# A two-layer block on one core: where the expert blocks of a chunk stand among the convolution's steps

## The chip, the core and the metric

The kernel runs on one core of one Trainium2 chip. The metric is the device time of one execution in microseconds. The core has a matrix engine (PE, with its weight load PEld), a vector engine (DVE), a scalar engine (ACT), GpSimd (POOL) and a sync engine (SP). Here POOL and SP issue all DMA transfers, POOL those with a list of row numbers (gathers and scatters), SP the plain ones.

## What is computed

The input is 4 images of 256 channels by 64 x 64 pixels, float32. First comes a deformable 3 x 3 convolution on the channel-normalised image, then a mixture of 8 experts of which each token takes 2:

```python
def reference(x, ...):
    # deformable convolution: each pixel and tap reads 4 neighbours at a learned offset
    pout = conv2d(ln_c(x), p_weight, p_bias)          # 27 numbers a pixel: 18 offsets, 9 masks
    sampled = bilinear(ln_c(x), base + offset) * sigmoid(mask)
    x = x + einsum('bckhw,ock->bohw', sampled, weight) + bias
    # mixture of experts on every pixel's token t of 256 numbers
    t = to_tokens(x); n = ln_t(t)
    rw, re = top_k(softmax(n @ router_w.T), 2)        # then rw / rw.sum()
    y = n
    for e in range(8):
        y = y + combine[:, e] * (gelu(n @ w1[e] + b1[e]) @ w2[e] + b2[e])
    return from_tokens(t + y)
```

## The kernel before

**Groups and iterations.** The 16,384 pixels are 32 groups of 512 (`GT`), each of 4 tiles of 128. One main loop (`iterate(body)`, iterations 8 to 51) is written out for every engine. In iteration i, group i is loaded and normalised (A), group i-2 gets its offsets (P), group i-8 is convolved (B), group i-9 is normalised and routed (M), and group i-10 has its tokens written to their experts' rows in DRAM (R). B runs in iterations 8 to 39, A up to 31, P up to 33.

**Steps.** An iteration has 18 steps (`PAIRS`), j = 0 to 17, two samples (tile, tap) each. For a step with B, POOL issues two gathers (`patch<-patch_table`, line 601, 128 rows of 4 KB each) into a ring of 8 buffers, ACT scales the first corner (line 691), DVE adds the other three (line 914, 6 instructions), PE transposes the pair (line 1196), ACT copies it (`sampT<-ps_t`, line 698, once a step) and PE multiplies it with the weights (line 1220). A gather waits until DVE is through with the sample 8 before it.

**Chunks and blocks.** The groups form 10 chunks (`CHUNKS`: 3, 4, 4, 4, 4, 4, 3, 2, 2, 2 groups). When a chunk's last group is at R, the iteration also lists its blocks (`list_blocks` on DVE, a chain of small operations that is spread over the blends of steps 2 to 5) and POOL writes 4 fillings (line 561). This happens in iterations 12, 16, 20, 24, 28, 32, 35, 37, 39 and 41; they are called **listing iterations** here. A chunk of n groups has 8n + 7 blocks (`BLOCKS`) of 128 tokens of one expert: 31 or 39, later 31 and 23, 326 in all. A block costs a load `zin<-z_rows` (SP, 136 KB), two transposes (line 1231, `take_block`), a copy of the expert's weights (ACT, line 717), four matmuls (line 1240, `hidden_block`), gelu (ACT, line 733), two matmuls with the second weights (line 1263, `result_block`, one step later), a DVE sum (line 948, four steps later) and a store `y_rows<-yout` (SP, 128 KB, five steps later). The trace shows each of these float32 matmuls as two records.

**Joins.** When all blocks of a chunk are stored, its groups are joined, one per iteration: 8 gathers `ygot<-y_rows` (POOL, line 575, between the gathers of steps 0 to 8), 8 DVE operations (lines 1070 and 1073), and in steps 1, 3 and 5 of the next iteration PE's lines 1324, 1332 and 1335 and the copy to `outT`. POOL's line 554, 8 scatters of R, stands between the gathers of steps 9 to 17.

**The order.** All of it is fixed when the program is written. `plan()` gives each block b a step `BEGINS[b]`, counted over all iterations, and each group an iteration `JOINS`. The phases (`FETCH`, `HIDDEN`, `RESULT`, `SUMMED`, `STORED`) are offsets from `BEGINS[b]`. A chunk may begin at step 0 of the iteration behind its listing iteration, and its blocks then take the steps that are 0 or 1 modulo 3: 12 in an iteration, until they are all placed. From iteration 40 on (no convolution) a block begins only every third step.

| iterations | 12 | 13 to 16 | 17 to 20 | 21 to 24 | 25 to 28 | 29 to 32 | 33 to 39 | 40 to 48 | 49 |
|---|---|---|---|---|---|---|---|---|---|
| blocks | 0 | 12, 12, 7, 0 | 12, 12, 12, 3 | 12, 12, 12, 3 | 12, 12, 12, 3 | 12, 12, 12, 3 | 12 each | 6 each | 1 |

Joins stand in iterations 16 to 18, 21 to 47, 49 and 50.

Of the kernel before, what the change touches and what calls it, by code (L numbers as in the profile page):

```python
# [25 lines left out]
PAIRS = SAMP // 2  # L26
# [8 lines left out]
LAG_P, LAG_X, LAG_B, LAG_M, LAG_R = 2, 7, 8, 9, 10  # L35
# [7 lines left out]
CHUNKS = (3, 4, 4, 4, 4, 4, 3, 2, 2, 2)  # L43
TOP = 2
SLOTS = TOP * TILES
BLOCKS = [SLOTS * n + E - 1 for n in CHUNKS]
# [3 lines left out]
FIRST = [sum(CHUNKS[:c]) for c in range(len(CHUNKS) + 1)]  # L50
# [37 lines left out]
def plan():  # L88


    begins, joins, step = [], [], -1
    last_b = FIRST[-1] + LAG_B
    for c, n in enumerate(CHUNKS):
        ready = (FIRST[c] + n - 1 + LAG_R + 1) * PAIRS
        for _ in range(BLOCKS[c]):
            step = max(step + 1, ready)
            while step % 3 == 2 if step // PAIRS < last_b else step % 3:
                step += 1
            begins.append(step)
        done = (step + (9 if step // PAIRS < last_b else 0) + PAIRS - 1) // PAIRS  # L100
        for _ in range(n):
            joins.append(max(done, joins[-1] + 1 if joins else 0))
    return begins, joins


BEGINS, JOINS = plan()


# [1293 lines left out]
```

## Time and profile before

| | |
|---|---|
| median of 3 runs | 2953.13 us (2950.73 to 2955.36) |
| the profiled execution | 2944.54 us, its span 2942.7 us |
| mean granted PE clock | 0.961 of 2.4 GHz |
| PE busy, weight load busy | 2543.9 us (86%), 2060.5 us (70%) |
| DVE, ACT, POOL busy | 2139.5 us (73%), 1484.7 us (50%), 1913.2 us (65%) |
| DMA | 868.08 MB, mean 295 GB/s |
| of these the gathers of samples | 1152 transfers of 512 KB |

The profiled execution lies 8.6 us below the median. Busy shares are averages over the span; PE's is that of pipelined, modelled instructions. What matters here is how long each iteration takes, and an iteration is read from the start of its first `sampT<-ps_t` copy on ACT (line 698) to that of the next iteration. Iteration 8 begins so at 111.3 us, iteration 13 at 451.4 us, iteration 33 at 2159.8 us, and the last convolution ends at 2713.1 us.

### The profile page before, as it was taken

How to read it: one execution, taken by the hardware profiler on the slowest of the kernel's cores; microseconds unless marked ns; L12 is line 12 of the kernel's file. 1: busy time of each engine (PE TensorE's matmuls, PEld its weight loads, DVE VectorE, ACT ScalarE, POOL GpSimd, SP SyncE). 2: the span in 40 equal slices, each digit the busy share in tenths (PEclk: the TensorE clock that was granted, in tenths of full speed). 3: DMA queues.
4: the chain of work that ended last, by engine and by line, in shares of the span. 5: the costliest groups of instructions: out<-in, count | busy, mean ns of one | idle time of the engine just before them, and what ended most of it. 6: DMA issues, size and time to landing. Idle time of an engine off the chain costs nothing.

```text
span 2942.7 us, 52851 instructions
## 1 busy us (share of the span) xinstructions
PE 2543.9 (86%) x14164; PEld 2060.5 (70%) x14164; DVE 2139.5 (73%) x6795; ACT 1484.7 (50%) x3547; POOL 1913.2 (65%) x1842
## 2 busy tenths in 40 slices
PE   5788878998799987999899998999889989999796
PEld 3466666776577775777677776777767777778564
DVE  4788886778777786787877778777877877777332
ACT  3454445554355544555455554555445555555453
POOL 2567776558766557666766667666777777775642
PEclk8899999999899999999999999999999999999897
DMA  5998988888988888999898889888899899997553
GB/s 166 347 342 325 332 283 303 293 300 276 327 312 306 292 281 302 318 321 314 298 314 313 305 312 332 312 306 304 293 316 317 311 338 322 339 326 242 175 183 103
DMA packets 344283, 868.08 MB, mean 295 GB/s; under 512 B 45869, under 2 KB 162741, under 8 KB 343865
## 3 DMA queue, kind: packets, MB, share of 16 engines
q0 software_dynamic: 193664, 684.44, 65.9%
q1 hardware_dynamic: 150328, 180.28, 18.6%
q8 instruction: 121, 1.98, 0.3%
q14 instruction: 170, 1.38, 0.1%
HBM read 723.90 MB, written 140.65 MB: 294 GB/s over the span
## 4 chain that ended last, share of the span: by engine, by line
PE 57%; DVE 13%; issue 9%; DMA 8%; POOL 7%; ACT 5%; ACTq 1%; SPq 0%; DVEq 0%; POOLq 0%
PE ps_conv L1220 19%; PE ps_y L1263 9%; PE ps_f L1240 9%; DVE samp L914 7%; DMA patch<-patch_table,idx_ring 7%; PE ps_m L1153 5%; POOL patch L601 5%; PE ps_t L1196 4%; PE ps_f L1231 2%; PE ps_n L1335 2%; ACT samp L691 2%; PE ps_n L1298 1%; POOL z_rows L554 1%; ACT hT L733 1%; DVE yout L948 1%
## 5 line engine op out<-in xcount | busy, mean ns | idle before, releaser
L914 DVE SCALAR_TENSOR_TENSOR samp<-patch,w_ring,samp 128x256 f32<-128x256 f32 x3456 | 1504.2, 478 | 415.4 <-ACT samp L691 411.8
L601 POOL DMA_INDIRECT patch<-patch_table,idx_ring x1152 | 1213.9, 1054 | 673.5 <-DVE samp L914 413.2
L1220 PE MATMUL ps_conv<-convw,sampT 128*128 128x256 f32 x4608 | 1139.7, 389 | 101.7 <-ACT sampT L698 101.4
L1220 PEld LDWEIGHTS ps_conv<-convw,sampT 128*128 128x128 f32 x4608 | 849.3, 195 | 211.6 <-ACT sampT L698 118.0
L691 ACT ACTIVATE samp<-patch,w_ring 128x256 f32<-128x256 f32 x1152 | 542.8, 512 | 335.9 <-DMA patch<-patch_table,idx_ring 317.1
L698 ACT COPY sampT<-ps_t 128x512 f32<-128x512 f32 x576 | 337.2, 585 | 336.6 <-PE ps_t L1196 334.2
L1263 PE MATMUL ps_y<-w2s,hT 128*128 x1304 | 347.2, 389 | 86.5 <-DVE yout L948 85.1
L1196 PE MATMUL ps_t<-ident,samp 128*128 128x128 f32 x2304 | 360.2, 280 | 39.1 <-DVE samp L914 39.0
L575 POOL DMA_INDIRECT ygot<-y_rows,yslot x256 | 278.4, 1088 | 155.5 <-DMA y_rows<-yout 79.6
L733 ACT ACTIVATE hT<-ps_f,b1s 128x128 f32<-128x128 f32 x596 | 186.8, 363 | 379.7 <-PE ps_f L1240 379.3
L1240 PE MATMUL ps_f<-zinT,w1e 128*128 128x128 f32 x2384 | 328.8, 281 | 52.0 <-ACT zinT L726 50.6
L1240 PEld LDWEIGHTS ps_f<-zinT,w1e 128*128 128x128 f32 x2384 | 301.1, 193 | 96.9 <-ACT zinT L726 90.5
L1196 PEld LDWEIGHTS ps_t<-ident,samp 128*128 128x128 f32 x2304 | 279.5, 145 | 116.8 <-DVE samp L914 53.9
L1263 PEld LDWEIGHTS ps_y<-w2s,hT 128*128 128x128 f32 x1304 | 237.7, 192 | 148.7 <-issue 122.0
L554 POOL DMA_INDIRECT z_rows<-z,slot x256 | 280.5, 1096 | 83.8 <-issue 76.7
L948 DVE SCALAR_TENSOR_TENSOR yout<-zin,ps_y 128x256 f32<-128x256 f32 x326 | 153.5, 471 | 103.0 <-PE ps_y L1263 102.9
L717 ACT COPY w1e<-w1s 128x512 f32 x326 | 205.2, 629 | 14.4 <-issue 14.0
L1153 PE MATMUL ps_m<-chan,offw 128*96 128x512 f32 x384 | 176.5, 599 | 0.0
L1231 PE MATMUL ps_f<-ident,zin 128*128 128x128 f32 x596 | 119.4, 283 | 37.0 <-ACT hT L733 34.8
L726 ACT COPY zinT<-ps_f 128x256 f32<-128x256 f32 x298 | 109.5, 367 | 15.8 <-PE ps_f L1231 14.9
L1231 PEld LDWEIGHTS ps_f<-ident,zin 128*128 128x128 f32 x596 | 70.1, 143 | 67.3 <-issue 64.9
L1153 PEld LDWEIGHTS ps_m<-chan,offw 128*96 128x96 f32 x384 | 62.6, 167 | 75.1 <-issue 72.6
(158 smaller groups left out, 1982.7 us busy)
## 6 DMA issues: line engine op xcount, KB each, us to landing
zin<-z_rows SPq DMA_DIRECT2D x326, 136.0 KB
y_rows<-yout SPq DMA_DIRECT2D x326, 128.0 KB
patch_table<-xt SPq DMA_DIRECT2D x96, 256.0 KB
patch<-patch_table,idx_ring POOLq DMA_INDIRECT x1152, 6.4
xb<-xg SPq DMA_DIRECT2D x34, 512.0 KB, 7.0
out<-outT SPq DMA_DIRECT2D x32, 512.0 KB
xa<-xg SPq DMA_DIRECT2D x26, 512.0 KB, 9.8
patch_table<-acc SPq DMA_DIRECT2D x16, 256.0 KB
```

The source lines that it names most:

```text
L554: nc.gpsimd.indirect_dma_start(z_rows, bass.IndirectOffsetOnAxis(slot[:, r, choice, t:t + 1], 0), z[:, r % 2, t], None).then_inc(s_scat[r ...
L575: nc.gpsimd.indirect_dma_start(ygot[:, choice, t], None, y_rows[c], bass.IndirectOffsetOnAxis(yslot[:, o, choice, t:t + 1], 0)).then_inc(s ...
L601: nc.gpsimd.indirect_dma_start(patch[:, n % GRING], None, table, bass.IndirectOffsetOnAxis(idx_ring[:, g % RING, s:s + 1], 0)).then_inc(s_ ...
L691: nc.scalar.activation(samp[:, n % SRING], patch[:, n % GRING, 0:C], ACT.Copy, scale=w_ring[:, gg % RING, 0, s:s + 1]).then_inc(s_first, 1)
L698: nc.scalar.copy(sampT[:, j % TRING], ps_t[j % 2][:]).then_inc(s_sampT, 1)
L914: ins = nc.vector.scalar_tensor_tensor(samp[:, n % SRING], src, w_ring[:, g % RING, c, s:s + 1], samp[:, n % SRING], ALU.mult, ALU.add)
L1153: ins = nc.tensor.matmul(ps_m[0:96], offw[:, cc, ky].rearrange("p x o -> p (x o)"), src, start=(n == 0), stop=(n == 5))
L1196: ins = nc.tensor.transpose(ps_t[j % 2][:, h, cc], samp[:, (2 * j + h) % SRING, cc * PT:(cc + 1) * PT], ident[:])
L1220: ins = nc.tensor.matmul(dst, sampT[:, j % TRING, h, cc], convw[:, k, cc], start=False, stop=(k == TAPS - 1 and cc == CC - 1), skip_group_ ...
L1231: ins = nc.tensor.transpose(block_bank(b)[:, 0, cc], zin[:, b % ZRING, cc * PT:(cc + 1) * PT], ident[:])
L1240: ins = nc.tensor.matmul(block_bank(b)[:, 1, fc], w1e[:, b % WRING, cc, fc * PT:(fc + 1) * PT], zinT[:, b % WRING, cc], start=(cc == 0), s ...
L1263: ins = nc.tensor.matmul(ps_y[:], hT[:, b % HRING, fc], w2s[:, bass.ds(e, 1), fc].rearrange("p o c -> p (o c)"), start=(fc == 0), stop=(fc ...
```

## The change

`plan()` no longer puts a chunk's blocks as early as it can, but spreads them evenly, with a spacing `gap`, over the steps until the next chunk is listed, no closer than 1.5 steps. The rule that left every third step free is dropped while there is convolution.

```diff
-    begins, joins, step = [], [], -1
+    begins, joins, step, at = [], [], -1, 0.0
     last_b = FIRST[-1] + LAG_B
+    ready = [(FIRST[c + 1] + LAG_R) * PAIRS for c in range(len(CHUNKS))] + [0]
     for c, n in enumerate(CHUNKS):
-        ready = (FIRST[c] + n - 1 + LAG_R + 1) * PAIRS
+        at = max(at, ready[c])
+        gap = max(1.5, (ready[c + 1] - at) / BLOCKS[c])
         for _ in range(BLOCKS[c]):
-            step = max(step + 1, ready)
-            while step % 3 == 2 if step // PAIRS < last_b else step % 3:
+            step = max(step + 1, int(at))
+            while step // PAIRS >= last_b and step % 3:
                 step += 1
+            at = max(at, step) + gap
             begins.append(step)
```

The plan of the changed kernel:

| iterations | 12 | 13 to 16 | 17 to 20 | 21 to 24 | 25 to 28 | 29 to 32 | 33 to 39 | 40 to 48 | 49 |
|---|---|---|---|---|---|---|---|---|---|
| blocks | 0 | 8, 8, 8, 7 | 10, 10, 10, 9 | 10, 10, 10, 9 | 10, 10, 10, 9 | 10, 10, 10, 9 | 12 each | 6 each | 1 |

Joins now stand in iterations 18 to 20 and 22 to 50. From iteration 33 on every block has the step that it had; the joins of groups 0 to 2 stand two iterations later and those of groups 3 to 29 one later; groups 30 and 31 keep theirs. No instruction of any engine is added or dropped but a few loads of row numbers.

Three places of the new order. **PE, iteration 24**, from the join's second part at step 5 to step 8 (line numbers of the changed file are 3 higher). Before:

```order
L1332 MATMUL ps_n<-ident,acc 128x128 x4
L1335 MATMUL ps_n<-combT,b2s 128x512
L1196 MATMUL ps_t<-ident,samp 128x128 x4
L1220 MATMUL ps_conv<-convw,sampT 128x256 x4
L1196 MATMUL ps_t<-ident,samp 128x128 x4
L1220 MATMUL ps_conv<-convw,sampT 128x256 x4
```

The same place of the changed kernel:

```order
L1335 MATMUL ps_n<-ident,acc 128x128 x4
L1338 MATMUL ps_n<-combT,b2s 128x512
L1199 MATMUL ps_t<-ident,samp 128x128 x4
L1234 MATMUL ps_f<-ident,zin 128x128 x2
L1223 MATMUL ps_conv<-convw,sampT 128x256 x4
L1266 ISA
L1266 MATMUL ps_y<-w2s,hT 128x256
L1266 ISA
L1266 MATMUL ps_y<-w2s,hT 128x256
L1243 MATMUL ps_f<-zinT,w1e 128x128 x4
L1199 MATMUL ps_t<-ident,samp 128x128 x4
L1223 MATMUL ps_conv<-convw,sampT 128x256 x4
```

Steps 6 and 7 held the convolution alone; now one block is taken and multiplied in step 6, between the same transposes and convolutions. **POOL, the first join of all.** Before, in iteration 16, it followed the scatters of iteration 15:

```order
L554 DMA z_rows<-z,slot 150272x272
L601 DMA patch<-patch_table,idx_ring 128x1024 x2
L575 DMA ygot<-y_rows,yslot 128x256
L601 DMA patch<-patch_table,idx_ring 128x1024 x2
L575 DMA ygot<-y_rows,yslot 128x256
```

The same rows stand in the changed program two iterations later, in iteration 18, behind the scatters of iteration 17:

```order
L557 DMA z_rows<-z,slot 150272x272
L604 DMA patch<-patch_table,idx_ring 128x1024 x2
L578 DMA ygot<-y_rows,yslot 128x256
L604 DMA patch<-patch_table,idx_ring 128x1024 x2
L578 DMA ygot<-y_rows,yslot 128x256
```

So iteration 16, which also lists a chunk, has no join any more. **PE, iteration 49**, where the last of all blocks is multiplied. Before:

```order
L1240 MATMUL ps_f<-zinT,w1e 128x128 x4
L1263 ISA
L1263 MATMUL ps_y<-w2s,hT 128x256
L1263 ISA
L1263 MATMUL ps_y<-w2s,hT 128x256
L1240 MATMUL ps_t<-zinT,w1e 128x128 x4
```

And of the changed kernel:

```order
L1243 MATMUL ps_f<-zinT,w1e 128x128 x4
L1327 MATMUL ps_n<-ident,comb 8x128 x4
L1266 ISA
L1266 MATMUL ps_y<-w2s,hT 128x256
L1266 ISA
L1266 MATMUL ps_y<-w2s,hT 128x256
L1335 MATMUL ps_n<-ident,acc 128x128 x4
L1338 MATMUL ps_n<-combT,b2s 128x512
L1243 MATMUL ps_t<-zinT,w1e 128x128 x4
```

The PE work of a join (of group 29, formerly in iteration 48) now stands among the last blocks.

## Rows read from the trace of the kernel before

**Rows 1.** Windows, one row per iteration (12 to 16, 20, 22, 24, 25, 28, 32, 34, 35).

```profile
core 0: us, PE busy (x) PEld busy (x) DVE busy (x) ACT busy (x) POOL busy (x), PEclk, DMA share, GB/s
...
371.80:451.40 79.60, 58.15 (x286) 45.77 (x284) 62.23 (x212) 31.99 (x68) 58.17 (x54) 0.90 0.82 290
451.40:541.20 89.80, 79.02 (x453) 65.90 (x452) 64.37 (x203) 48.30 (x119) 52.36 (x50) 0.95 0.86 304
541.20:626.10 84.90, 77.25 (x454) 64.30 (x452) 62.29 (x198) 46.30 (x116) 49.88 (x49) 1.00 0.87 300
626.10:703.30 77.20, 68.45 (x390) 56.53 (x388) 58.33 (x190) 39.53 (x95) 51.81 (x48) 0.98 0.84 282
703.30:793.20 89.90, 64.56 (x280) 49.64 (x279) 68.17 (x223) 32.44 (x69) 71.22 (x66) 0.83 0.85 295
...
1052.60:1136.30 83.70, 61.87 (x328) 49.88 (x326) 62.04 (x206) 35.59 (x80) 58.06 (x56) 0.94 0.83 283
...
1223.70:1310.10 86.40, 80.42 (x470) 66.19 (x468) 65.72 (x206) 47.88 (x118) 57.70 (x57) 1.00 0.90 312
...
1396.80:1475.60 78.80, 65.22 (x344) 51.71 (x342) 64.21 (x213) 37.05 (x83) 57.45 (x57) 0.96 0.88 303
1475.60:1565.20 89.60, 82.13 (x470) 67.70 (x468) 67.41 (x211) 48.27 (x118) 59.97 (x60) 0.97 0.91 321
...
1738.20:1820.60 82.40, 67.05 (x344) 52.17 (x342) 65.31 (x216) 37.00 (x83) 61.79 (x60) 0.94 0.87 304
...
2080.20:2159.80 79.60, 62.69 (x328) 49.03 (x326) 62.75 (x204) 34.45 (x77) 58.55 (x57) 0.96 0.87 295
...
2243.70:2322.10 78.40, 72.38 (x438) 62.32 (x436) 60.74 (x180) 43.72 (x108) 58.26 (x56) 1.00 0.92 323
2322.10:2403.50 81.40, 73.20 (x438) 62.23 (x436) 63.14 (x191) 44.17 (x108) 62.71 (x58) 1.00 0.93 328
```

**Rows 2.** Timeline of ACT in iteration 22: the copies of steps 0, 6 and 9.

```profile
1223.70 0.58 ACT L698 COPY sampT<-ps_t 128x512 f32<-128x512 f32 x1 [5.00 <-PE ps_t L1196]
...
1256.39 0.58 ACT L698 COPY sampT<-ps_t 128x512 f32<-128x512 f32 x1
...
1268.44 0.59 ACT L698 COPY sampT<-ps_t 128x512 f32<-128x512 f32 x1
```

**Rows 3.** Timeline of ACT in iteration 24: copies of steps 6 and 9.

```profile
1428.76 0.58 ACT L698 COPY sampT<-ps_t 128x512 f32<-128x512 f32 x1
...
1435.74 0.59 ACT L698 COPY sampT<-ps_t 128x512 f32<-128x512 f32 x1
```

**Rows 4.** Timeline of PE in iteration 22, steps 5 to 7: join and block.

```profile
1254.65 1.12 PE L1335 MATMUL ps_n<-combT,b2s 8*128 8x512 f32 x2
...
1256.19 0.38 PE L1231 MATMUL ps_f<-ident,zin 128*128 128x128 f32 x2
...
1258.14 1.11 PE L1240 MATMUL ps_f<-zinT,w1e 128*128 128x128 f32 x8
...
1262.14 1.03 PE L1263 MATMUL ps_y<-w2s,hT 128*128 x4
```

**Rows 5.** Waits in iteration 22 (engine, line, released by: us, times, longest).

```profile
POOL patch L601 <- DVE samp L914: 16.1, 11, 4.0
```

**Rows 6.** Waits in iteration 24, same columns.

```profile
ACT samp L691 <- DMA patch<-patch_table,idx_ring: 19.7, 15, 5.1
```

**Rows 7.** The page's costliest groups: POOL's gathers of samples (mean ns after the busy time).

```profile
L601 POOL DMA_INDIRECT patch<-patch_table,idx_ring x1152 | 1213.9, 1054 | 673.5 <-DVE samp L914 413.2
```

**Rows 8.** Timeline of POOL around the first join.

```profile
687.62 4.40 POOL L575 DMA_INDIRECT ygot<-y_rows,yslot  x1 [0.83 <-issue]
...
720.03 7.17 POOL L548 TENSOR_TENSOR rs_b<-ve_b,minus_half 128x4 f32<-128x4 f32 x1
```

**Rows 9.** The page's GB/s in 40 slices of the span.

```profile
GB/s 166 347 342 325 332 283 303 293 300 276 327 312 306 292 281 302 318 321 314 298 314 313 305 312 332 312 306 304 293 316 317 311 338 322 339 326 242 175 183 103
```

**Rows 10.** Timeline of POOL: the first gather of the last two joins.

```profile
2908.77 0.94 POOL L575 DMA_INDIRECT ygot<-y_rows,yslot  x1 [40.82 <-DMA y_rows<-yout]
```

## The prediction, made before the changed kernel was run

> **What bounds the kernel now.** The place of the change is the stretch of iterations 13 to 32, so I first cut the span into iterations and read one row of busy times, clock and DMA rate for each. An iteration with 12 blocks and a join takes 86.4 us (the row at 1223.70 [rows 1]), and this repeats: 26 and 27 take 86.5 each (1565.20 to 1738.20, halved), 29 to 31 too (1820.60 to 2080.20, a third) [rows 1]. Iterations 13 to 16 take 341.8 us (451.4 to 793.2), and the next four periods of four 343.1, 339.3, 345.0 and 339.2 us (borders 793.2, 1136.3, 1475.6, 1820.6 and 2159.8), each border the start or the end of a row [rows 1]. The reader should see two things there. The twelve-block rows have PE busy for 80.4 of 86.4 us at a clock of 1.00. The rows with 3 or 0 blocks are hardly shorter: 78.8 and 82.4 us with 3 blocks and a join, 83.7 with 3 blocks and no join, 89.9 with none [rows 1]. If PE's work alone set the time, nine blocks less would save far more than the 4 to 8 us seen.
>
> The waits say why. In iteration 22 POOL waits 16.1 us for DVE to free a gather's buffer [rows 5]: the gathers are ahead and PE sets the pace. In iteration 24 ACT waits 19.7 us for gathers to land [rows 6]: there the gathers set it, and PE idles (busy 65.2 of 78.8 us [rows 1]). So the kernel changes its bound inside each period of four iterations, and PE time that the light iteration has to spare is not used.
>
> **The price of a block on PE.** Steps 6 to 8 hold two whole blocks in iteration 22 (begun in steps 6 and 7) and none in iteration 24. They last 1268.44 - 1256.39 = 12.05 us [rows 2] against 1435.74 - 1428.76 = 6.98 us [rows 3]: 2.5 us a block. The instructions agree: 0.38 + 1.11 + 1.03 = 2.5 us [rows 4]. In the first six steps one block less (4 against 5) saves only 32.69 - 31.96 = 0.7 us (1223.70 to 1256.39, 1396.80 to 1428.76 [rows 1 to 3]), partly because the light iteration lists a chunk there. Since most steps are of the first kind I take 2.3 us, with 2.0 and 2.5 as ends.
>
> **What else an iteration costs.** A join's PE work stands in the iteration behind it. Where there is none, 12 blocks take 84.9 us (at 541.20 [rows 1]), so it costs 1.5. Listing a chunk where PE is the bound is seen at 2322.10: 81.4 us beside 78.4 in the iteration before, both with 12 blocks and a join: +3.0.
>
> **The sum, iteration by iteration.**
> 13 has 8 blocks in place of 12: 89.8 - 9.2 = 80.6. 14 and 15 have 8: 84.9 - 9.2 = 75.7, and 1 us each because the gathers come near: 76.7 each. 16 has 7 blocks, lists a chunk and loses its join: 84.9 - 11.5 + 3.0 = 76.4 by PE; but iteration 12, which lists with no block at all, took 79.6 [rows 1], so I take 79.6. Sum 313.6, against 341.8: -28.2.
> Ten blocks take 84.9 - 4.6 = 80.3 without a join's PE work and 86.4 - 4.6 = 81.8 with it; the listing iteration with 9 takes 86.4 - 6.9 + 3.0 = 82.5. With joins in 18 to 20, 17 and 18 have no such work: 80.3 + 80.3 + 81.8 + 82.5 = 324.9. The first join brings two long POOL instructions, 4.40 and 7.17 us [rows 8], where a gather takes 1.05 [rows 7]; they move from iteration 16 to 18, and I leave 3 us for what the gathers' lead doesn't cover. 327.9 against 343.1: -15.2.
> 21 to 24: one iteration (22, behind 21 that has no join) is without, 326.4 against 339.3: -12.9. 25 to 28 and 29 to 32 have four: 327.9 each against 345.0 and 339.2: -17.1 and -11.3.
> Together -84.7 us. I take back 8 us, since the new iterations lie close to the gathers' own pace and the trace has a recovery of 89.6 - 86.4 = 3.2 us behind a light iteration (at 1475.60 [rows 1]); half of that in each of five periods. Left: -77.
>
> **The tail.** Iterations 33 to 39 have the same blocks and one join each as before, and I cost them at nothing: their joins are only of another group. From 40 on one join more remains, since the shift takes it out of the main stretch and puts it into iteration 48, with its PE work in 49. The last joins wait for the last block's store (POOL idle for 40.8 us until then [rows 10]), so PE work ahead of the last block counts: two products with `combT` of 1.12 us for two records [rows 4], each with its four transposes, and the four of `comb`, all about 3.5 us, up to 6 if the clock is low. Its gathers lie in POOL's idle 40.8 us. +3.6.
>
> Total about -73 us. The profiled execution's span would go from 2942.7 to about 2870 us; the median of the runs lies 8.6 us above the profiled execution, so the forecast is 2953.1 - 73 = 2880 us.
>
> **Moves that I cost at nothing.** The block work of ACT (weights copy, gelu) and of DVE (sum) moves with it; neither is the bound in iteration 22 (47.9 and 65.7 of 86.4 us busy [rows 1]). On SP the load of the next chunk's first block waits for the last scatter of the listing iteration; the stores of the last blocks are now queued behind it, where before they were long done. They are needed by the DVE sum three blocks later, about five steps, some 20 us. The join of the chunk comes a whole iteration later, so its wait for stores is gone. A block's result is now mostly a step away from the next block's start, which can only ease PE's waits between blocks.
>
> **Rival A, the forecast: PE stays the bound** at 10 and 9 blocks. For it: iteration 34 ran 12 blocks, a join and all scatters in 78.4 us with PE still at 1.00 and the DMA engines at 323 GB/s. The gathers can thus be had in less than 81.8 us. What it lacks is the load and the table writes of A. Against it: how close this comes. Iteration 22 moved 86.4 x 312 = 27.0 MB; two blocks less are 0.53 MB less, and 26.4 MB at 323 GB/s are 81.8 us, just PE's time. Up to 342 GB/s are seen in a slice with convolution [rows 9]. The block price hangs on 53 blocks (20 iterations of 12 would hold 240, and these hold 187): at 2.0 us the time is 16 us higher, at 2.5 us 11 lower. With 8 us either way for what I took back, A gives 2861 to 2904 us. Chance 0.74.
>
> **Rival B: the DMA engines set the pace** at the 312 GB/s of iteration 22 [rows 1]. Then 10 blocks need 26.4 / 0.312 = 84.7 us, and a listing iteration 82.4 + 6 x 0.264 MB / 0.312 = 87.5 us. A period is 341.6 us, as now; only iterations 13 to 16, with less traffic, gain some 20. With the tail: -16, 2937 us. Against it stand the rates of iterations 34 and 35. Chance 0.15, with much in between A and B.
>
> **Rival C: the clock.** The light iterations have a granted clock of 0.94 to 0.97 and iteration 16 has 0.83, the full ones 1.00 [rows 1]; the mean says that part of the time went at 1.2 in place of 2.4 GHz. If the thinner iterations all went at 0.96, PE's 75.8 us of work would take 3.2 us more in each of 20, 63 us, and the time would be 2945 us. Against it: iteration 34 held 1.00 with PE busy 72.4 of 78.4 us, 92%, and 10 blocks make 75.8 of 81.8, 93%. Chance 0.05.
> The Trainium skill, "Perfetto Trace Analysis", section "Matmul Optimizations", says that the matmul engine scales its power with its use, so that matmuls should be run back to back in batches; by that rule, spreading blocks out would bring rival C's time. The rows at 1.00 speak against it here.
>
> **Rival D, slower: the loop of gathers.** Eight buffers, POOL's 56 transfers in a listing iteration with a join, and the landing set a floor that does not depend on blocks. Iteration 16, with list, join and no block, took 89.9 us. If every listing iteration with a join takes 89.9, the one behind it 3.2 more, and the others 84.7, a period is 89.9 + 3.2 + 254.1 = 347.2 us, +5.6 in each of four, and with the tail +26: 2979 us. It decides from an average of 85.2 us over iterations 13 to 32 ((1708.4 - 4) / 20) on. Against it: iterations 24 (78.8) and 35 (81.4). Chance 0.06.
>
> **The numbers.** Forecast 2880 us. The range 2862 to 2930 us takes in A and the half of B that lies toward it, and leaves out C, D and the worst of B. A measurement of this kernel can tell about 0.2%, 6 us. Faster by more: A 0.74, B 0.14, C 0.02, together 0.90. Within: 0.05. Slower: 0.05.
>
> **What would show it.** Right: ten-block iterations of 81 to 83 us that repeat to a tenth, clock 1.00, POOL waiting for DVE and not ACT for gathers; iterations 13 to 16 in about 314 us; iteration 33 starting about 77 us earlier; the last block's sum about 3.5 us later after iteration 39's end than before. Wrong: ACT waits of over 10 us for gathers in the ten-block iterations (B, D), or a clock under 0.98 in them (C).

## The result and the profile after

The changed kernel takes 2859.7 us (median of 4 runs, 2850.83 to 2864.33) against 2952.93 us before: a ratio of 0.968 (95% interval 0.966 to 0.971), 93 us less. The forecast was 2880 us with a range from 2862 to 2930 us; the direction was right, the gain lies in the iterations that the forecast named, and the time lies 2 us below the range. The profiled execution took 2864.2 us, its span 2862.4 us.

Windows of the changed kernel, cut into iterations as in [rows 1] (13, 16, 17, 20, 22, 23, 24, 25 and 34):

```profile
core 0: us, PE busy (x) PEld busy (x) DVE busy (x) ACT busy (x) POOL busy (x), PEclk, DMA share, GB/s
...
452.30:533.80 81.50, 70.73 (x395) 60.38 (x396) 62.31 (x199) 43.81 (x102) 51.74 (x49) 0.94 0.89 317
...
685.00:761.50 76.50, 66.43 (x388) 55.92 (x388) 63.97 (x211) 40.76 (x95) 54.62 (x52) 1.00 0.90 318
761.50:850.00 88.50, 77.20 (x427) 65.85 (x425) 63.44 (x201) 44.53 (x107) 56.22 (x54) 0.92 0.88 311
1009.00:1092.30 83.30, 78.29 (x432) 65.56 (x431) 68.87 (x225) 44.48 (x106) 59.11 (x56) 0.94 0.92 325
1174.10:1256.70 82.60, 73.49 (x423) 61.95 (x422) 64.36 (x203) 44.03 (x107) 61.51 (x60) 0.96 0.93 326
1256.70:1334.90 78.20, 75.20 (x441) 62.31 (x440) 65.55 (x212) 45.59 (x110) 56.29 (x54) 1.00 0.90 320
1334.90:1420.00 85.10, 78.30 (x432) 65.48 (x431) 67.98 (x221) 44.51 (x106) 62.49 (x60) 0.94 0.90 318
1420.00:1497.80 77.80, 75.35 (x442) 62.70 (x441) 63.64 (x203) 45.46 (x110) 56.99 (x57) 1.00 0.94 336
...
2157.20:2235.80 78.60, 72.51 (x438) 62.16 (x436) 60.70 (x180) 43.69 (x108) 58.81 (x56) 1.00 0.91 322
```

Iterations 13 and 16 fell from 89.8 and 89.9 to 81.5 and 76.5 us. The others are no longer alike, though their plans nearly are: with ten blocks 17 takes 88.5, 22 takes 82.6 and 25 takes 77.8 us (in a second profiled execution of the same kernel, e9 below, these three take 82.6, 82.8 and 77.6, so that one iteration can differ by 6 us between two executions); iteration 24, which lists and has nine blocks, takes 85.1 us, longer than the 78.8 it took with three [rows 1]. Iteration 34, whose code is the same, kept its time (78.6, before 78.4).

| iterations | before, us | forecast | after |
|---|---|---|---|
| 13 to 16 | 341.8 | 313.6 | 309.2 |
| 17 to 20 | 343.1 | 327.9 | 330.8 |
| 21 to 24 | 339.3 | 326.4 | 327.7 |
| 25 to 28 | 345.0 | 327.9 | 325.2 |
| 29 to 32 | 339.2 | 327.9 | 327.2 |
| taken back in the forecast | | +8 | |
| sum | 1708.4 | 1631.7 | 1620.1 |
| 33 to 39 | 553.2 | 553.2 | 554.8 |
| the rest to the end of the span | 229.7 | 233.3 | 235.1 |

The border between the last two rows is the end of ACT's last copy `sampT`, 2713.1 us before; PE's last matmul of the convolution ends 4 us later, in both kernels alike.

Where the time came from is best read from PE, which is the engine nearest to being full. First the whole stretch in one window, of the kernel before and of the changed one (columns as above):

```profile
451.40:2159.80 1708.40, 1512.18 (x8507) 1234.56 (x8506) 1299.07 (x4150) 883.85 (x2128) 1140.10 (x1103) 0.98 0.88 306
```

```profile
452.30:2072.40 1620.10, 1500.89 (x8489) 1255.12 (x8490) 1292.70 (x4142) 887.29 (x2125) 1153.04 (x1095) 0.96 0.91 322
```

PE was idle for 1708.4 - 1512.2 = 196 us, and now for 1620.1 - 1500.9 = 119 us; its busy time, the same instructions, shrank by 11 us. What PE waited for in the same two windows (operation, released by: us in total, times, longest), before:

```profile
PE ps_conv L1220 <- ACT sampT L698: 64.5, 28, 7.6
PE ps_y L1263 <- DVE yout L948: 53.0, 55, 2.4
PE ps_f L1240 <- ACT zinT L726: 34.3, 23, 4.3
PE ps_f L1231 <- ACT hT L733: 21.4, 45, 0.6
PE ps_t L1196 <- DVE samp L914: 10.4, 12, 2.3
```

and in the changed kernel:

```profile
PE ps_f L1243 <- ACT zinT L729: 101.9, 54, 6.0
PE ps_y L1266 <- DVE yout L951: 13.0, 13, 2.1
PE ps_f L1234 <- ACT hT L736: 2.8, 6, 0.5
```

Four waits went or shrank: for `sampT` (64.5 us, 60 of them in the five listing iterations), for the DVE sum of the block before (53.0 to 13.0), for gelu (21.4 to 2.8) and for samples (10.4). One grew: PE now waits 101.9 us in place of 34.3 for ACT's copy `zinT` of a block's transposed tokens. The changed kernel's timeline in iteration 24, step 10, shows that wait:

```profile
1376.83 0.94 POOL L604 DMA_INDIRECT patch<-patch_table,idx_ring  x1 [0.30 <-issue]
...
1378.07 1.00 POOL L557 DMA_INDIRECT z_rows<-z,slot  x1 [0.30 <-issue]
...
1378.62 0.59 ACT L701 COPY sampT<-ps_t 128x512 f32<-128x512 f32 x1
...
1379.38 0.98 POOL L604 DMA_INDIRECT patch<-patch_table,idx_ring  x1 [0.30 <-issue]
...
1380.67 0.99 POOL L564 DMA_INDIRECT z_rows<-zeros,zidx  x1 [0.30 <-issue]
...
1381.96 1.18 POOL L604 DMA_INDIRECT patch<-patch_table,idx_ring  x1 [0.30 <-issue]
...
1382.41 0.51 ACT L694 ACTIVATE samp<-patch,w_ring 128x256 f32<-128x256 f32 x1 [3.20 <-DMA patch<-patch_table,idx_ring]
...
1385.77 0.51 ACT L694 ACTIVATE samp<-patch,w_ring 128x256 f32<-128x256 f32 x1 [2.85 <-DMA patch<-patch_table,idx_ring]
...
1386.18 0.35 ACT L729 COPY zinT<-ps_f 128x256 f32<-128x256 f32 x1
...
1386.59 2.08 PE L1243 MATMUL ps_f<-zinT,w1e 128*128 128x128 f32 x8 [5.88 <-ACT zinT L729]
...
1388.45 3.42 PE L1301 MATMUL ps_n<-rw,zT 128*128 128x8 f32 x16
```

ACT is through with step 10's `sampT` and turns to the two scalings of step 13. It waits 3.20 and 2.85 us for their gathers to land. Behind them in its queue stands the block's copy `zinT`, which needed nothing of them. PE has waited 5.88 us for it, and then runs at the lower clock level: line 1301 (the router's matmul, 1298 in the kernel before) takes 3.42 us. The granted clock of the 10 us behind the stop is 0.50, the lower of the two levels:

```profile
1386.00:1396.00 10.00, 9.41 (x39) 8.93 (x40) 3.86 (x16) 4.01 (x10) 5.33 (x6) 0.50 0.80 314
```

The rows of POOL say why the gathers are late here: POOL issues one transfer behind another, 0.30 us apart, with a scatter or a filling between two gathers, and never waits for a free buffer in this place.

### The profile page after: what moved, and what is told of

Read it like the earlier page. It is cut to its first block, busy times and chain, and to the rows that moved or that the text cites. A ratio compares the mean times of both kernels' runs of the same rounds, so it can differ in the third digit from the quotient of the medians.

```text
span 2862.4 us, 52851 instructions
## 1 busy us (share of the span) xinstructions
PE 2543.8 (89%) x14164; PEld 2083.9 (73%) x14164; DVE 2136.9 (75%) x6795; ACT 1490.8 (52%) x3547; POOL 1936.5 (68%) x1842
## 4 chain that ended last, share of the span: by engine, by line
PE 46%; DMA 16%; DVE 13%; POOL 10%; issue 9%; ACT 4%; ACTq 1%; SPq 1%; POOLq 0%; DVEq 0%
PE ps_conv L1223 15%; DMA patch<-patch_table,idx_ring 14%; DVE samp L917 8%; PE ps_f L1243 7%; POOL patch L604 6%; PE ps_y L1266 6%; PE ps_m L1156 5%; PE ps_t L1199 4%; POOL z_rows L557 2%; PE ps_n L1338 2%; ACT samp L694 2%; DMA y_rows<-yout 2%; PE ps_n L1301 2%; PE ps_f L1234 1%; POOL ygot L578 1%
## 5 line engine op out<-in xcount | busy, mean ns | idle before, releaser
L604 POOL DMA_INDIRECT patch<-patch_table,idx_ring x1152 | 1241.8, 1078 | 574.0 <-DVE samp L917 300.5
L1243 PE MATMUL ps_f<-zinT,w1e 128*128 128x128 f32 x2384 | 347.0, 291 | 120.7 <-ACT zinT L729 119.1
L1243 PEld LDWEIGHTS ps_f<-zinT,w1e 128*128 128x128 f32 x2384 | 308.4, 199 | 183.0 <-ACT zinT L729 179.0
L578 POOL DMA_INDIRECT ygot<-y_rows,yslot x256 | 272.1, 1063 | 149.6 <-DMA y_rows<-yout 77.1
```

Source lines behind the costliest of these rows:

```text
L578: nc.gpsimd.indirect_dma_start(ygot[:, choice, t], None, y_rows[c], bass.IndirectOffsetOnAxis(yslot[:, o, choice, t:t + 1], 0)).then_inc(s ...
L604: nc.gpsimd.indirect_dma_start(patch[:, n % GRING], None, table, bass.IndirectOffsetOnAxis(idx_ring[:, g % RING, s:s + 1], 0)).then_inc(s_ ...
L1243: ins = nc.tensor.matmul(block_bank(b)[:, 1, fc], w1e[:, b % WRING, cc, fc * PT:(fc + 1) * PT], zinT[:, b % WRING, cc], start=(cc == 0), s ...
```

## The experiments

### Parts of the change

**e1** spreads the first chunk alone, **e2** all chunks but the first, **e3** leaves every block where it was and only puts the joins where the changed kernel has them.

```diff
# e1                                    (e2: the condition is "if c else 1.5")
-        gap = max(1.5, (ready[c + 1] - at) / BLOCKS[c])
+        gap = max(1.5, (ready[c + 1] - at) / BLOCKS[c]) if c == 0 else 1.5
# e3, on the kernel before ("..." stands for the numbers between)
 BEGINS, JOINS = plan()
+JOINS = [18, 19, 20, 22, 23, 24, ..., 48, 49, 50]
```

> Only the first chunk's 31 blocks are spread (8, 8, 8, 7 in iterations 13 to 16, its joins in 18 to 20); all other blocks and joins stand as in the kernel before. Theory (two bounds that alternate; gains add up over chunks): the changed kernel's trace has iterations 13 to 16 in 309 us against 342, so about -32 us, with up to 3 given back in iteration 18: 2922 us. Rival (the gain comes from the four equal periods, and the first one only moves waits into 17 to 20): -10 us or less, 2943 us or more.

Measured: 2925.3 us, ratio 0.990 (0.987 to 0.993), -26 us against 2951.3 of its set. Iterations 13 to 16 took 314.9 us, 17 to 32 1369.6 (before 1366.6). The theory holds, a little smaller.

> The first chunk's blocks and joins stay as before; the blocks of all later chunks are spread, with joins one iteration later from group 3 on. Theory: 1366.6 us for iterations 17 to 32 become about 1311 as in the changed kernel, -55, and the last convolution to the end gets 5 us longer: -50, 2903 us. If e1 and e2 add up to the whole change (-93), no interplay between the parts is left. Rival (the periods gain only because the first join is out of the listing iteration 16): -20 us, 2933 us.

Measured: 2871.9 us, ratio 0.973 (0.969 to 0.977), -79 us. Iterations 17 to 32 took 1296.8 us, less than the 1310.9 of the changed kernel itself. The theory had the direction and was too small: -50 us were expected. The two parts come to -105 us against -93 for the whole (-87 in e9). That the parts disturb each other is not shown by this: the intervals of the two parts are about 9 and 11 us wide to either side, and e9, the changed kernel again, took 1300.7 us for 17 to 32, 4 us more than e2.

> All blocks as before, only the joins stand where the changed kernel has them. Theory: iteration 16, with a join, a listing and no block, falls from 89.9 us to about 80, and the join moved into iterations 48 and 49 costs 4 to 5.5 us: together -6 us, 2947 us. Rival (where the joins stand is what the change really gains by): -25 us or more, 2928 us or less.

Measured: 2943.3 us, ratio 0.997 (0.996 to 0.999), -8 us, as the theory had it. The new places of the joins are a small gain by themselves. Iteration 16 of e3:

```profile
700.80:780.80 80.00, 60.04 (x286) 46.88 (x284) 62.76 (x212) 32.60 (x69) 60.58 (x54) 0.87 0.84 294
```

80.0 us where it was 89.9 with the join [rows 1]. The rest to the end of the span got 3.5 us longer (229.7 to 233.2), which is the join among the last blocks.

### The copy behind the gathers

**e4** is the changed kernel with ACT's order mended, **e5** the kernel before with the same edit. The copy's place behind the scalings is dropped for iterations with convolution.

```diff
                         keep_pair(j)
+                        if (b := block_at(i, j, BEGUN)) is not None:
+                            if b == 0:
+                                first_weights(b)
+                            take_block(b)
                         if PAIRS * g + j + LEAD < PAIRS * groups:
                             first_corner(PAIRS * g + j + LEAD)
```

> The changed kernel with one more edit: on ACT the copy of a block's transposed tokens (zinT) stands ahead of the two scalings of samples that belong to the pair three steps later, not behind them. Theory (in the changed kernel's listing iterations ACT waits 3 us each for two gathers with that copy behind it, and PE waits 5.9 us for the copy; the same, smaller, elsewhere): step 10 of iterations 20, 24 and 28 falls from 12 to 15 us to about 8, and other waits of PE for zinT go: -20 to -40 us against the changed kernel, about 2830 us. Rival (the gathers are late anyway and PE waits for the samples one step later): within 5 us of the changed kernel, 2855 to 2865 us.

Measured: 2789.5 us, ratio to the kernel before 0.944 (0.941 to 0.947). That is 70 us less than the changed kernel and the fastest version of this study with the full computation. PE's waits in its iterations 13 to 32, and the windows of iteration 24 and of the whole stretch:

```profile
PE ps_f L1246 <- ACT zinT L729: 25.9, 26, 3.3
PE ps_y L1269 <- ACT hT L736: 25.8, 17, 5.0
PE ps_y L1269 <- DVE yout L954: 20.0, 19, 3.3
PE ps_f L1237 <- ACT hT L736: 13.5, 14, 2.1
```

```profile
1303.40:1383.50 80.10, 75.39 (x432) 62.90 (x430) 67.50 (x221) 44.99 (x107) 62.98 (x60) 0.98 0.93 333
453.20:2005.10 1551.90, 1460.53 (x8491) 1233.69 (x8490) 1289.14 (x4138) 887.07 (x2125) 1144.59 (x1093) 0.99 0.94 335
```

The wait for `zinT` is down from 101.9 to 25.9 us, PE's busy time for the same work from 1500.9 to 1460.5 us with the clock at 0.99 in place of 0.96, and iteration 24 from 85.1 to 80.1 us. The rival falls, and the theory was too small: -20 to -40 us were expected, and step 10 of iterations 20, 24 and 28 fell from 12.4, 15.1 and 13.4 us to 9.0, 10.0 and 8.8. Part of what the edit gained comes back as waits for gelu (2.8 to 39 us over lines 1269 and 1237).

> The kernel before with the edit of e4 alone (ACT copies zinT ahead of the two scalings). Theory: in the kernel before PE waits only 34 us for zinT between iterations 13 and 32, against 102 us in the changed kernel, since its blocks stand mostly where the gathers are ahead; so the edit is worth 15 to 35 us here, 2920 to 2937 us. Rival (the edit is worth its 70 us in either plan, and so has nothing to do with the spreading): about 2882 us.

Measured: 2929.6 us, ratio 0.993 (0.992 to 0.995), -20 us. The same edit is worth 70 us behind the change and 20 without it. So two thirds of the wait for `zinT` are what the change brought, by putting blocks into steps where the gathers are not ahead; the other third, 34.3 us, the kernel before had already, and the edit brought it to 15.1.

**e11** also puts the block's gelu ahead of the scalings (`hidden_block(b)` right behind `take_block(b)` above, and out of its old place).

> The kernel of e4 with a block's gelu also ahead of the two scalings. In e4 PE still waits 39 us for the gelu (hT) between iterations 13 and 32. Theory (the same head-of-line wait on ACT): 10 to 30 us less than e4, 2760 to 2780 us. Rival (ACT then waits for PE's matmuls of the block with the scalings behind it, and DVE and the gathers start later): slower than e4 by 10 us or more.

Measured: 3019.7 us, ratio 1.022 (1.020 to 1.024): 230 us more than e4. The rival is right, more than it said. PE's waits in iterations 13 to 32:

```profile
PE ps_y L1271 <- DVE yout L956: 99.3, 47, 4.4
...
PE ps_conv L1228 <- ACT sampT L701: 15.2, 8, 4.4
```

The copy needs only a transpose that PE has just made; gelu needs four matmuls that PE makes after the convolution of the pair before. ACT stands still until then (382 us in this stretch, 183 in the changed kernel), and so do the scalings, DVE's sums (waits for `yout` 99.3 us) and the next gathers. The stretch takes 1655.4 us against 1551.9 in e4, and iterations 33 to 39, with 12 blocks each, 688 against 547.

### Blocks right behind each other

**e8** keeps the counts per iteration and pulls every second block up to its neighbour.

```diff
             begins.append(step)
+        if c < 5:
+            for k in range(BLOCK0[c] + 1, BLOCK0[c + 1], 2):
+                begins[k] = begins[k - 1] + 1
```

> The changed kernel with the same number of blocks in every iteration, but up to iteration 32 every second block is pulled to the step right behind the one before it (begins like 0, 1, 4, 5, 7, 8, 11, 12, 15, 16). Theory (a block right behind another makes PE wait for the gelu and for the DVE sum, 74 us between iterations 13 and 32 of the kernel before against 16 in the changed one): +25 to +60 us against the changed kernel, 2885 to 2920 us. Rival (only the count per iteration matters, as the prediction's one price for a block had it): within 8 us of the changed kernel, 2850 to 2868 us.

Measured: 2886.8 us, ratio to the kernel before 0.979 (0.977 to 0.980), 27 us more than the changed kernel (22 more than e9), the theory at its low end. PE's waits in iterations 13 to 32:

```profile
PE ps_f L1246 <- ACT zinT L732: 67.3, 36, 5.7
PE ps_y L1269 <- DVE yout L954: 59.6, 49, 3.7
PE ps_f L1237 <- ACT hT L739: 19.6, 42, 0.6
```

59.6 + 19.6 = 79 us for the sum and for gelu, against 16 in the changed kernel and 74 in the one before. Of the 63 us, 35 come back at once as less waiting for `zinT`. So the price of a block depends on its neighbour: the count alone, as the forecast had it, doesn't give the time.

### Bytes, ring and scatter

**e6** (on the changed kernel), **e7** (on the kernel before) and **e10** (on e4) leave out two of the four corners: each gather brings 256 KB, and the buffers are set to zero once at the start.

```diff
-                        patch[:, n % GRING], None, table,
+                        patch[:, n % GRING, 0:2 * C], None, table,
```

> The changed kernel, but each gather of a sample brings only the first half of its bytes (2 of 4 corners, 256 KB in place of 512; the other half of the buffer keeps zeros). Order and number of instructions as before. Theory (PE's waits for zinT are ACT's waits for gathers that land late, and bytes make them late): they nearly vanish, and the time falls as with e4 or more: 2770 to 2800 us. Rival (the gathers are late by POOL's issue, 1.3 us for each transfer whatever its size): 2840 us or more.

Measured: 2804.9 us, -55 against the changed kernel: less than the theory (2800 us at most), more than the rival. The median from issue to landing fell from 6.5 to 3.8 us, but PE's wait for `zinT` only to two thirds, where I had it nearly vanish:

```profile
PE ps_f L1244 <- ACT zinT L730: 68.1, 46, 4.3
```

> The kernel before with the halved gathers of e6 (two corners left out). Theory (light iterations are bound by gathers, heavy ones by PE): iterations with 12 blocks stay within 1 us of 86.4, those with 3 or 0 blocks fall from 79 to 90 us to 70 or less; PE's waits for sampT (64.5 us between iterations 13 and 32) go. In all -60 to -90 us, 2865 to 2890 us, so the changed kernel's gain is mostly gone when set against this one. Rival (the heavy ones wait for gathers too): below 2840 us.

Measured: 2924.6 us, ratio 0.991 (0.989 to 0.993), only -25 us. Its iterations 22 and 24:

```profile
1211.20:1297.80 86.60, 80.62 (x470) 66.09 (x468) 65.71 (x206) 47.81 (x118) 57.90 (x57) 1.00 0.67 203
1384.30:1465.80 81.50, 67.18 (x344) 52.20 (x342) 65.45 (x216) 36.35 (x82) 59.91 (x57) 0.94 0.63 195
```

The heavy iteration stayed at 86.6 us with a third less traffic, so PE bounds it, as said. But the light one took 81.5 us, not 70 or less: with half the bytes it is as long as ever (28 took 81.5 as well, before 82.4). My expectation missed: bytes are not what held these iterations. Where they did cost something is in iterations 16 (84.0 in place of 89.9 us) and 25 (86.6 in place of 89.6).

> The kernel of e4 with the halved gathers of e6 (two corners left out). In e4 the DMA engines move 335 GB/s between iterations 13 and 32, 94% busy. Theory (with ACT's order mended, the bytes of the gathers are what holds e4): another 20 to 50 us go, 2740 to 2770 us. Rival (PE's own work and POOL's issue hold it): within 12 us of e4, 2778 to 2800 us.

Measured: 2761.4 us, ratio to the kernel before 0.935 (0.933 to 0.936), 28 us less than e4. The theory holds at its small end: in e4 bytes cost some 28 us at 335 GB/s. Its iterations 13 to 32:

```profile
461.90:1981.10 1519.20, 1453.16 (x8492) 1231.36 (x8490) 1288.31 (x4138) 884.84 (x2124) 1157.89 (x1093) 0.99 0.71 218
```

PE is busy for 96% of them. POOL's 1157.9 us look like less, but between two of its transfers stand 0.30 us in which it waits for nothing that the trace shows. With these it is an estimate of 1157.9 + 1093 x 0.30 = 1486 us, 98% of the stretch (95% in e4, 91% in the changed kernel, 86% in the one before). So POOL's issue is nearly full here too.

**e12** is the kernel before with `GRING = 6`.

> The kernel before with 6 gather buffers in place of 8. Theory (a light iteration is held by how fast POOL can issue its 48 to 56 transfers, about 1.3 us each, not by how many gathers are in flight): light iterations get up to 4 us longer, heavy ones stay within 1 us of 86.4: 2950 to 2975 us. Rival (the loop of gather, landing, ACT, DVE over the ring sets them, so that 6 buffers in place of 8 cost up to a third): light iterations and iterations 8 to 12 go to 90 us and more, 3020 us or more.

Measured: 3078.3 us, ratio 1.043 (1.041 to 1.046), +127 us. Iterations 9, 22 and 28:

```profile
181.10:250.00 68.90, 57.38 (x286) 46.01 (x285) 57.29 (x186) 32.10 (x68) 44.23 (x40) 0.93 0.86 302
1280.20:1369.20 89.00, 80.96 (x468) 65.94 (x468) 65.88 (x206) 48.51 (x119) 57.52 (x57) 1.00 0.86 303
1816.90:1906.10 89.20, 70.72 (x342) 54.84 (x342) 64.61 (x212) 36.95 (x83) 60.94 (x60) 0.90 0.83 281
```

The rival is right on the total and half right on where. Iteration 9, without any block, went from about 61 to 68.9 us, the light iteration 28 from 82.4 to 89.2 [rows 1], but the heavy one too, from 86.4 to 89.0. How far the gathers can run ahead matters everywhere. With e7 this leaves POOL's issue of 56 transfers, each about 1.35 us from start to start by [rows 7] and the 0.30 us between two of them, and the ring as what holds a light iteration. POOL's waits in iteration 28 of the kernel before speak for the issue:

```profile
POOL patch L601 <- issue: 7.8, 26, 0.3
POOL patch L601 <- DVE samp L914: 6.8, 10, 1.9
```

With 8 buffers POOL waits 6.8 of 82.4 us for one to come free, and 56 x 1.35 = 76 us, an estimate, go to issuing. With 6 buffers the wait is 14.8 of 89.2 us. So the light iteration is held by the issue first and by the ring second. No run changed the issue alone, and a larger ring was not run.

**e9** is the changed kernel again, five rounds.

> The changed kernel once more, for its time beside the others of this set and for how much single executions differ. The prediction carried the 8.6 us between the profiled execution and the median of the kernel before over to the changed kernel. Theory: that is the scatter of single executions and no offset: the executions of the changed kernel spread over about 13 us here too, median 2852 to 2864 us.

Measured: 2864.4 us median (2849.62 to 2865.80), ratio 0.969 (0.966 to 0.971); single executions spread over 16 us. The kernel before spread from 2943.9 to 2959.1 us in the same set. The profiled execution of e9 lies 10.2 us below its median, that of e11 11.5 us above, and over the 14 versions of this study the mean is under 1 us: scatter, as the theory had it.

## Why the prediction missed, step by step

**The direction and the place** were right. Bytes do not bound the heavy iterations (e7), where PE is busy for 80.6 of 86.6 us; the light ones waste PE's time, and each period of four got 12 to 20 us shorter, the first one 33.

**The step that failed is the sum, in two terms.** First, "I take back 8 us" for the gathers' nearness: without it the stretch was forecast 84.7 us shorter, and it became 88.3 us shorter; a second execution (e9) had it at 1612.0 us, 96 less. Second, "the median of the runs lies 8.6 us above the profiled execution": I carried this over as if it belonged to the kernel. It is the scatter of single executions. The profiled execution of the changed kernel lies 4.5 us above its median. From the forecast of 2880 to 2859.7 us, 13 us are this term, and nearly 8 the span (2862.4 against 2870). Had either term been left out, the range would have taken the time in. The time lies only 2 us outside, less than single executions differ; e9's median, 2864.4 us, would lie inside.

**The price of a block** (2.3 us whatever stands beside it) gave about the right iterations for reasons that cancel, which is luck. I cost the wider spacing at nothing, as something that "can only ease PE's waits". It took away 59 us of waits for the sum and for gelu; e8 puts them back. (The first six steps, from which the low end of the price came, hold 3 blocks against 4, and not "4 against 5"; the difference of one block stands.)

**What I didn't see** is the copy `zinT` behind the scalings in ACT's order. It costs 68 us more in waits than before, and slow clock on top (e4: 70 us in all). The gathers do come near, as the 8 us had it, but their price appears on ACT's queue and is much larger, and the waits that the change took away cover it. The program's order on ACT showed it; I asked whether ACT was busy (47.9 of 86.4 us) and not what stands at the head of its queue. None of my rivals had it.

**Repeating iterations** ("81 to 83 us that repeat to a tenth"): wrong. With nine or ten blocks they take 77.5 to 88.5 us. 13 to 16 in about 314: 309.2, of it iteration 16, forecast at 79.6, 76.5. The four listing iterations 20, 24, 28 and 32 take 83.3 to 85.3, forecast 82.5.

**The tail**: the last block's sum came 5.0 us later after the end of iteration 39, forecast 3.5. Half of it stood there already before block 323, half fell on the last two blocks, among the join's matmuls. e3 has 3.5 us for the join alone.

**Rival B** (the DMA engines hold 312 GB/s): wrong, the stretch ran at 322 and in e4 at 335 GB/s. **Rival C** (the clock; its sum gives 2943 us and not 2945): it happened in part. The mean granted clock of the stretch fell from 0.98 to 0.96 where I had 1.00, and with 0.92 in iteration 17 and 0.96 in 22 the sign that I had named for C appeared, while ACT's waits for gathers there stayed at 7.5 and 5.5 us, under the 10 named for B and D. But it was no effect of thinner work, since e4 has the same blocks in the same steps at 0.99. The lower level was granted for 116 us of the stretch, in 19 pieces, and 16 of them came right behind a stop of PE for `zinT` of 2.2 to 6.0 us; in e4 it was 41 us, in 8 pieces. The rule of the Trainium skill that I weighed there ("Perfetto Trace Analysis", "Matmul Optimizations": run matmuls back to back, in batches) is borne out in this sense: a stop of PE cost clock, the spreading of the blocks alone did not. **Rival D** (gathers' loop, 89.9 us for a listing iteration with a join): wrong, they take 83 to 85 us; but e12 shows that the loop is near, and the trace of iteration 24 that POOL's part in it, 56 transfers one behind another, makes the gathers late.

## What to carry to other kernels

Where a kernel alternates between two bounds, work of the one kind can be moved into the stretches of the other; set the forecast beside the idle time there, not only beside the work moved. Here PE idled 93 us in the five listing iterations (89.9 - 64.6 in 16, and so on in 20, 24, 28 and 32 [rows 1]) and the stretch got 88 us shorter; that the two are so near is partly chance, since other waits went and came at the same time. Before moving work to new places in a fixed order, read on every in-order engine what stands ahead of each moved instruction at the new place, since a wait that was harmless where the loads were ahead can hold it there. And a few us between one profiled execution and a median are scatter until more executions say otherwise.

## What was not expected of the hardware

- Half the bytes for each gather (256 in place of 512 KB) cut the median from issue to landing from 6.4 to 3.9 us, but left a light iteration at 81.5 us and moved the whole by 25 of 2950 us.
- 335 GB/s with the DMA engines 94% busy were kept up over 1552 us in e4, of gathers with rows of 4 KB for the most part.
- POOL leaves 0.30 us between two of its transfers, which its busy share does not count: 71% busy (1153.0 of 1620.1 us) in the changed kernel's iterations 13 to 32 are 91% with them, by the estimate under e10.
- A stop of PE of 5.9 us was followed by its lower clock: the same 16 records of the router's matmul took 3.42 us, and 1.85 us in e4 in the same place, where PE did not stop.
